# The four engines' orders of the steps of a pass, set anew

## The chip, the cores and the metric

The kernel runs on one core of one Trainium2 chip. The metric is the device time in microseconds (us) of one execution; the number given for a kernel is the median of several runs. Five engines work beside each other: TensorE (PE in the profile, with PEld for its weight loads), VectorE (DVE), ScalarE (ACT), GpSimd (POOL) and SyncE (SP, which here only issues DMAs). Each carries out its own list of instructions in order, and the lists meet only at semaphores.

## The reference, cut to what matters

Sixteen sequences of 64 tokens of width 256 go through three layers, each behind a LayerNorm and each added to its input:

```python
x = x + xattn(layernorm(x), ctx, ctx)   # 16 heads of 16, sparsemax over 256 context keys
x = x + attn(layernorm(x))              # 16 heads, window of 7 keys, softmax; K and V go through W_lat
x = x + ffn(layernorm(x))               # router: softmax, top 2 of 8 experts; gelu(x @ up) @ down
```

Sparsemax is `clip(score - tau, 0)`, with tau such that the row sums to one. All is float32.

## The kernel before, in words

The 1024 tokens are eight tiles of 128 (two sequences each). What a tile needs up to the router is cut into four stages, and the stages run as a software pipeline of eleven passes: pass k runs stage F of tile k, M of tile k-1, B of tile k-2 and C of tile k-3. Passes 3 to 7 hold all four stages; 0 to 2 fill the pipeline and 8 to 10 drain it. Behind them comes a loop over the experts, which the change leaves alone.

- **F**: LayerNorm (`stats`, `norm`), projections (`queries`, `keys`, `v0`, `v1`), the scores of 16 rows of heads (`scores0` to `scores3`, two PSUM banks each, copied out by ACT at line 558), and from the mean and spread of the scores a first guess of tau (`start0`, `start1`: eight BN_STATS of DVE at line 738, then nine small POOL operations, lines 858 to 866).
- **M**: five rounds that bring tau to its value. A round k evaluates `sum(relu(score - u))` for 16 rows, 11 on ACT (line 621) and 5 on DVE (line 751), in thirds `sumsk0`, `sumsk1`, `sumsk2`; DVE's `updatek` (lines 775 to 800) makes the next u. The first third of a round waits for that update, and `sums00` waits for both POOL guesses of the tile: `act.wait_ge(*due("start_step", t, PER["start_step"]))`. `general` (lines 806 to 810) makes a flag for rows that have not converged.
- **B**: `flag` and `tau` (DVE copies the transposed tau out as `uT`, line 672), `again0`, `weights0`, `again1`, `weights1` (lines 420 and 433: the scores once more, transposed, minus tau; DVE at line 678 and ACT at line 566 clip them out of the banks), `attend` (line 448), `out`, then the second layer: `norm2`, `qkv` (line 467), `latent`, `windows` (line 491; DVE adds the window's mask at line 706 and takes the maxima at line 710, POOL subtracts them at line 887, tile `e`), `exp2` (ACT, line 593), `sum2` (DVE's sums at line 713, then POOL's product at line 892, tile `a`).
- **C**: `turn2` (PE transposes `a`, line 503; ACT copies it out, line 599), `attend2` (line 517; ACT copies it out as `o2T`, line 604), `proj`, LayerNorm (`norm3`), `router`, `logits`.

A pass is a list of steps for each engine, in the table `ORDER`; `steps_of` goes through it and leaves out the steps of stages that have no tile in that pass. An engine carries out its part of a step only when the parts ahead of it in its own list have gone out, so the lists set which work may fill which wait. PSUM has eight banks, and which steps share one is in `BANKS`; a bank is written again only when its last content has been read, and the order of the fills is that of PE's list. So `again0` (banks 4 to 7) waits for the copy of `attend2` out of bank 6, and `windows` (banks 7, 4, 5, 6) for whatever was last put into those. DVE's `tau` first copies the flag (line 814), reads it into a register and branches, and then waits for PE's transpose into `uT`, which stands behind `again0` on PE.

SP loads the next tiles of x and of the context two tiles ahead and stores the rows of the second layer five tiles behind; its list is not part of `ORDER`. In the last passes some routing work stands ahead of named steps (`exp2`, `sum2`, `logits`).

Of the kernel before, what the change touches and what calls it, by code (L numbers as in the profile page):

```python
# [25 lines left out]
B, L, D = 16, 64, 256  # L26
# [23 lines left out]

ORDER = {
    "PE": """
        C:turn2 B:flag C:attend2 B:again0 F:stats B:tau B:weights0 F:norm B:again1 B:weights1 F:queries B:attend
        C:proj B:out F:keys B:norm2 C:router B:qkv F:scores0 F:scores1 B:latent B:windows F:scores2 C:logits F:scores3
        F:v0 F:v1""",
    "ACT": """
        C:turn2 F:stats C:attend2 M:sums00 M:sums01 B:weights0 M:sums02 F:norm M:sums10 B:weights1 M:sums11 M:sums12
        B:attend M:sums20 M:sums21 M:sums22 B:norm2 F:keys M:sums30 C:router B:qkv F:scores0 B:latent F:scores1
        M:sums31 M:sums32 F:scores2 F:scores3 B:exp2 M:sums40 M:sums41 M:sums42""",
    "DVE": """  # L60
        B:tau F:stats M:sums00 F:norm B:weights0 M:sums01 M:sums02 M:update0 B:weights1 F:queries M:sums10 M:sums11
        M:sums12 M:update1 M:sums20 C:proj B:out M:sums21 B:norm2 C:norm3 M:sums22 M:update2 B:qkv M:sums30 M:sums31
        M:sums32 B:latent F:start0 B:windows M:update3 C:logits M:sums40 B:sum2 F:start1 M:sums41 M:sums42 F:v0
        M:update4 M:general F:v1""",
    "POOL": """
        F:stats C:proj B:out C:router C:logits F:xb F:start0 B:windows B:sum2 F:start1""",
}
ORDER = {engine: [tuple(x.split(":")) for x in text.split()] for engine, text in ORDER.items()}
LAG = {"F": 0, "M": 1, "B": 2, "C": 3}
# [1294 lines left out]
```

How the kernel before makes its waits and increments, by code:

```python
        def wait_free(pe, name, t):  # L157
            before = fills_till(name, t) - 1
            if not (isinstance(before, int) and before == 0):
                pe.wait_ge(sem(f"bank{WHERE[name][0]}_free"), before)
# [137 lines left out]
        def sp_front(sp, n, i):  # L299
            t = 2 * n + i
            if not (isinstance(n, int) and n == 0):
                sp.wait_ge(*due("xb", t - 2))
                sp.wait_ge(*due("xn1", t - 2))
                sp.wait_ge(*full("k1", t - 2))
                sp.wait_ge(*full("v0", t - 2))
                sp.wait_ge(*full("v1", t - 2))
            sp.dma_start(xin[i][:, :], x_d[bass.ds(t, 1), :, :].rearrange("t p d -> p (t d)")).then_inc(sem(f"x_in{i}"), 16)
            sp.dma_start(ctxT[i][:, :, :], c_d[:, :, bass.ds(t * (BT * LC), BT * LC)]).then_inc(sem(f"ctx_in{i}"), 16)
# [2 lines left out]
        def sp_keep(sp, t):  # L312
            sp.wait_ge(*read_out("pr", t))
            sp.dma_start(sums_d[t, :, :], x2[:, :]).then_inc(sem("x_kept"), 16)
# [2 lines left out]
        def ln_stats(dve, n, x, t):  # L318
            dve.bn_stats(out=ln[n]["st"][:, :], in_=x).then_inc(sem(f"ln{n}_stats"), 1)
            dve.wait_ge(*due(f"ln{n}_stats", t))
            parted(dve)
            dve.bn_aggr(out=ln[n]["mv"][:, :], in_=ln[n]["st"][:, :]).then_inc(sem(f"ln{n}_mean"), 1)
# [1 line left out]
        def ln_rstd(pool, n, t):  # L324
            pool.wait_ge(*due(f"ln{n}_mean", t))
            parted(pool)
            pool.tensor_scalar(ln[n]["ve"][:, :], ln[n]["mv"][:, 1:2], EPS, 1.0, ALU.add, ALU.mult).then_inc(sem(f"ln{n}_var"), 1)
```

## Time and profile before

| what | value |
|---|---|
| median of 3 runs (lowest, highest) | 665.93 us (665.4, 670.72) |
| the profiled execution: its time, its span | 666.1 us, 664.3 us |
| granted TensorE clock, mean over the span | 0.799 |
| busy share of the span: PE, PEld, DVE, ACT, POOL | 74%, 61%, 55%, 53%, 26% |
| expert loop, end of the span | from 502.6 us on |

The span runs from the first to the last instruction; about 2 us of the execution lie around it. The busy shares mix three parts with different limits: the filling of the pipeline, the steady passes, and the expert loop, in which PE works almost alone. In rows of the timeline the columns are start (us from the span's start), length (us), engine, line and operation, tile written and tiles read, and in brackets the idle time of the engine ahead of it with what ended it. PE's records count each float32 matmul twice.

### The profile page before, as it was taken

The numbers are of one execution on the slowest core, as the hardware profiler recorded it, in microseconds if no ns is written. First come the engines' busy times: TensorE is split into PE (matmuls) and PEld (weight loads), VectorE is DVE, ScalarE is ACT, GpSimd is POOL, SyncE is SP. The second block draws the span as 40 slices with busy tenths as digits, with TensorE's granted clock in tenths as the row PEclk, the third lists the DMA queues.
The fourth block names the chain that finished last, engine by engine and source line by source line (L and its number), as shares of the span: only waits on it lengthen the run. The fifth ranks groups of instructions, "written<-read, shape, count | busy, mean of one in ns | idle before, by whom it ended". The sixth has DMA issues, their size and how long they took to land.

```text
span 664.3 us, 13827 instructions
## 1 busy us (share of the span) xinstructions
PE 493.6 (74%) x4612; PEld 402.2 (61%) x4612; DVE 365.4 (55%) x1416; ACT 349.6 (53%) x1139; POOL 175.0 (26%) x284
## 2 busy tenths in 40 slices
PE   1843696798797797797797775365525999998993
PEld 0522565576576675675575664354514999997993
DVE  1456779679689689779779767624440111111110
ACT  1369787787787787778778686511201111111110
POOL 3130513323313303403403501201460112221111
PEclk9866798587787778778769778687555999998997
DMA  8010420100100100693000000000221465555223
GB/s 269 2 40 1 164 77 9 33 9 1 42 10 1 41 10 2 170 302 103 1 2 9 1 3 8 1 10 0 96 90 34 138 188 159 167 143 172 42 34 79
DMA packets 35700, 44.32 MB, mean 67 GB/s; under 512 B 6528, under 2 KB 30080, under 8 KB 35616
## 3 DMA queue, kind: packets, MB, share of 16 engines
q1 hardware_dynamic: 20384, 21.83, 11.3%
q10 hardware_dynamic: 10608, 12.67, 5.7%
q0 software_dynamic: 4640, 8.99, 5.7%
q8 instruction: 33, 0.54, 0.3%
q14 instruction: 35, 0.29, 0.1%
HBM read 28.96 MB, written 15.57 MB: 67 GB/s over the span
## 4 chain that ended last, share of the span: by engine, by line
PE 39%; DVE 23%; ACT 14%; POOL 10%; issue 7%; DMA 4%; SPq 1%; POOLq 0%; ACTq 0%; DVEq 0%
ACT junk L621 11%; PE bank L1091 9%; PE bank L1101 9%; DVE junk L751 5%; PE bank L420 4%; PE bank L448 4%; DVE st_scores L738 2%; PE bank L433 2%; POOL guess L862 2%; POOL e L887 2%; PE bank L517 2%; DVE aT L678 2%; DVE q L630 2%; PE bank L369 1%; PE bank L467 1%
## 5 line engine op out<-in xcount | busy, mean ns | idle before, releaser
L621 ACT ACTIVATE junk<-scores,u_it 128x256 bf16<-128x256 f32 x440 | 217.0, 500 | 21.0 <-POOL u_it L866 11.4
L751 DVE SCALAR_TENSOR_TENSOR junk<-scores,u_it,blank 128x256 bf16<-128x256 f32 x200 | 87.9, 487 | 2.6 <-POOL u_it L866 2.5
L1107 ACT ACTIVATE scores<-bank 128x512 f32<-128x512 f32 x38 | 22.7, 597 | 126.2 <-PE bank L1091 116.0
L621 ACT ACTIVATION_READ_ACCUMULATOR junk<-scores,u_it 128x1 f32 x440 | 85.0, 193 | 0.0
L1091 PE MATMUL bank<-xn1T,wup 128*128 128x128 f32 x608 | 75.6, 286 | 4.8 <-issue 3.4
L1091 PEld LDWEIGHTS bank<-xn1T,wup 128*128 128x128 f32 x608 | 75.2, 202 | 6.4 <-issue 3.8
L1101 PE MATMUL bank<-wdn,scores 128*128 128x256 f32 x304 | 69.0, 380 | 0.3 <-DVE xn L1133 0.3
L1140 POOL DMA_INDIRECT sums<-xn,token x19 | 29.5, 1551 | 128.2 <-DVE xn L1133 128.2
L1101 PEld LDWEIGHTS bank<-wdn,scores 128*128 128x128 f32 x304 | 56.3, 190 | 7.6 <-issue 0.7
L345 PE MATMUL bank<-ident,xn 128*128 128x128 f32 x88 | 20.2, 327 | 48.9 <-DVE xn L334 38.7
L387 PE MATMUL bank<-wv,ctxT 128*128 128x256 f32 x128 | 47.8, 553 | 8.9 <-ACT scores L558 8.9
L328 POOL TENSOR_SCALAR ve<-mv 128x1 f32<-128x1 f32 x24 | 5.5, 229 | 171.7 <-DVE mv L322 171.4
L387 PEld LDWEIGHTS bank<-wv,ctxT 128*128 128x128 f32 x128 | 36.5, 292 | 22.1 <-ACT scores L558 14.0
L738 DVE BATCH_NORM_STATS2 st_scores<-scores 128x6 f32<-128x256 f32 x128 | 43.3, 411 | 10.8 <-ACT scores L558 10.0
L345 PEld LDWEIGHTS bank<-ident,xn 128*128 128x128 f32 x88 | 11.0, 158 | 60.5 <-DVE xn L334 36.6
L1125 DVE COPY xn1T<-bank 128x256 f32<-128x256 f32 x20 | 8.5, 425 | 65.6 <-PE bank L345 65.6
L558 ACT ACTIVATE scores<-bank 128x512 f32<-128x512 f32 x64 | 34.2, 607 | 13.3 <-PE bank L401 13.3
L448 PE MATMUL bank<-aT,vz 128*32 128x64 f32 x1024 | 35.4, 222 | 3.5 <-DVE aT L678 3.5
L448 PEld LDWEIGHTS bank<-aT,vz 128*32 128x32 f32 x1024 | 34.2, 109 | 5.4 <-ACT aT L566 4.1
L377 PE MATMUL bank<-ctxT,wk 128*128 128x512 f32 x64 | 32.3, 653 | 0.0
L433 PE MATMUL bank<-uT,wdn 32*128 32x256 f32 x256 | 30.0, 607 | 3.1 <-DVE uT L672 3.1
L858 POOL TENSOR_TENSOR guess<-st_scores 128x8 f32<-128x8 f32 x16 | 4.5, 281 | 104.0 <-DVE st_scores L738 104.0
(153 smaller groups left out, 881.7 us busy)
## 6 DMA issues: line engine op xcount, KB each, us to landing
lists<-blank SPq DMA_DIRECT2D x1, 8480.0 KB, 33.9
wup<-in_upT ACTq DMA_DIRECT2D x6, 1024.0 KB, 4.9
wdn<-in_downT ACTq DMA_DIRECT2D x6, 1024.0 KB, 8.6
ctxT<-in_ctxT SPq DMA_DIRECT2D x8, 512.0 KB, 3.7
xn<-lists SPq DMA_DIRECT2D x20, 128.0 KB, 2.1
wup<-in_upT POOLq DMA_DIRECT2D x2, 1024.0 KB, 8.4
wdn<-in_downT POOLq DMA_DIRECT2D x2, 1024.0 KB, 7.1
xin<-in_x SPq DMA_DIRECT2D x8, 128.0 KB, 2.0
```

Source lines behind the costliest of these rows:

```text
L345: last = nc.tensor.transpose(dst[:, c * P:(c + 1) * P], src[:, c * P:(c + 1) * P], ident[:, :])
L377: last = mm(ps(f"k{c}")[:, :], wk[:, kk, c * P:(c + 1) * P], ctxT[i][:, kk, :], start=(kk == 0), stop=(kk == KC - 1))
L387: last = mm(ps(step)[:, j * D:(j + 1) * D], ctxT[i][:, kk, m:m + P], wv[:, kk, :], start=(kk == 0), stop=(kk == KC - 1))
L433: last = mm(ps(f"t{b * G + g}")[:, c * LC:(c + 1) * LC].rearrange("p (k q) -> p k q", q=P), pick[32 * g:32 * g + 32, b * KC + c, :], uT[32 ...
L448: last = mm(ps("av")[32 * g:32 * g + 32, c * P + b * L:c * P + (b + 1) * L], vz[i][:, 2 * b + kk, par, c * P + 32 * g:c * P + 32 * g + 32] ...
L558: act.activation(flat(s_sb[i][:, b, 2 * g:2 * g + 2, :]), ps(f"s{m}")[:, :], ACT.Copy).then_inc(*emptied(f"s{m}"))
L621: last = act.activation(junk[:, b, j, :], s_sb[i][:, b, j, :], ACT.Relu, bias=u_it[:, it, b, j:j + 1], accum_out=f_it[:, it, b, j:j + 1])
L738: last = dve.bn_stats(out=st[i][:, b, j, :], in_=s_sb[i][:, b, j, :])
L751: last = dve.scalar_tensor_tensor(out=junk[:, b, j, :], in0=s_sb[i][:, b, j, :], scalar=u_it[:, it, b, j:j + 1], in1=zeros, op0=ALU.add, o ...
L1091: last = mm(bank[f // 4][:, (f % 4) * P:(f % 4 + 1) * P], wup[i][:, kk, f * P:(f + 1) * P], xeT[:, kk, :], start=(kk == 0), stop=(kk == KC ...
L1101: last = mm(bank[2][:, 0:D], hT[:, f, :], wdn[i][:, f, :], start=(f == 0), stop=(f == FC - 1))
L1140: pool.indirect_dma_start(out=sums, out_offset=bass.IndirectOffsetOnAxis(ap=token[:, 0:1], axis=0), in_=ye[:, :], in_offset=None, compute_ ...
```

## The change: the four lists of a pass

Only the table `ORDER` differs. No step is added or taken away, no code of a step changes, `BANKS` and SP's list stay as they are. The whole diff:

```diff
 ORDER = {
     "PE": """
-        C:turn2 B:flag C:attend2 B:again0 F:stats B:tau B:weights0 F:norm B:again1 B:weights1 F:queries B:attend
-        C:proj B:out F:keys B:norm2 C:router B:qkv F:scores0 F:scores1 B:latent B:windows F:scores2 C:logits F:scores3
+        C:turn2 B:flag C:attend2 B:again0 B:tau B:weights0 B:again1 F:stats B:weights1 F:norm B:attend C:proj B:out
+        F:queries F:keys B:norm2 B:qkv F:scores0 B:latent C:router B:windows F:scores1 F:scores2 C:logits F:scores3
         F:v0 F:v1""",
     "ACT": """
-        C:turn2 F:stats C:attend2 M:sums00 M:sums01 B:weights0 M:sums02 F:norm M:sums10 B:weights1 M:sums11 M:sums12
-        B:attend M:sums20 M:sums21 M:sums22 B:norm2 F:keys M:sums30 C:router B:qkv F:scores0 B:latent F:scores1
-        M:sums31 M:sums32 F:scores2 F:scores3 B:exp2 M:sums40 M:sums41 M:sums42""",
+        C:turn2 M:sums00 F:stats C:attend2 M:sums01 M:sums02 B:weights0 M:sums10 B:weights1 M:sums11 M:sums12 F:norm
+        B:attend M:sums20 M:sums21 M:sums22 F:keys B:norm2 M:sums30 M:sums31 M:sums32 B:qkv B:latent F:scores0
+        C:router F:scores1 M:sums40 F:scores2 F:scores3 B:exp2 M:sums41 M:sums42""",
     "DVE": """
-        B:tau F:stats M:sums00 F:norm B:weights0 M:sums01 M:sums02 M:update0 B:weights1 F:queries M:sums10 M:sums11
-        M:sums12 M:update1 M:sums20 C:proj B:out M:sums21 B:norm2 C:norm3 M:sums22 M:update2 B:qkv M:sums30 M:sums31
-        M:sums32 B:latent F:start0 B:windows M:update3 C:logits M:sums40 B:sum2 F:start1 M:sums41 M:sums42 F:v0
-        M:update4 M:general F:v1""",
+        B:tau M:sums00 M:sums01 B:weights0 M:sums02 F:stats M:update0 F:norm B:weights1 M:sums10 M:sums11 M:sums12
+        M:update1 M:sums20 M:sums21 M:sums22 B:out C:proj B:norm2 M:update2 M:sums30 F:queries M:sums31 M:sums32 B:qkv
+        C:norm3 M:update3 B:latent M:sums40 B:windows C:logits F:start0 M:sums41 M:sums42 B:sum2 F:start1 M:update4
+        M:general F:v0 F:v1""",
     "POOL": """
-        F:stats C:proj B:out C:router C:logits F:xb F:start0 B:windows B:sum2 F:start1""",
+        F:stats F:xb B:out C:proj C:router B:windows F:start0 C:logits B:sum2 F:start1""",
 }
```

A step that an engine has no part in (`F:stats` on PE and ACT, `C:logits` on POOL) issues nothing there.

## Rows read from the trace of the kernel before

**Rows 1.** The view by stretches; one stretch is one pass, from uT copy to copy.

```profile
core 0: us, PE busy (x) PEld busy (x) DVE busy (x) ACT busy (x) POOL busy (x), PEclk, DMA share, GB/s
...
128.00:179.70 51.70, 42.54 (x455) 32.55 (x455) 41.56 (x162) 40.08 (x139) 15.14 (x29) 0.76 0.05 17
...
281.30:332.30 51.00, 42.17 (x455) 32.27 (x455) 41.40 (x162) 40.06 (x139) 15.13 (x29) 0.77 0.51 138
...
383.10:431.30 48.20, 26.99 (x389) 22.71 (x389) 33.58 (x131) 32.38 (x116) 6.84 (x8) 0.75 0.01 4
```

**Rows 2.** The chain that ended last, where pass 6 meets pass 7: start, us, what.

```profile
324.50 0.80 DVE vz L660 x4
...
326.82 0.16 DVE far L810
...
329.13 0.39 ACT o2T L604
...
329.77 2.09 PE bank L420 x32
...
332.31 0.29 DVE uT L672
```

**Rows 3.** DVE's timeline in pass 6: uT, window masks, the update behind the maxima, BN_STATS.

```profile
281.27 0.29 DVE L672 COPY uT<-bank 128x128 f32<-128x128 f32 x1 [4.41 <-PE bank L425]
...
312.03 1.40 DVE L706 TENSOR_TENSOR a<-bank,wbias 128x256 f32<-128x256 f32 x4
...
314.70 0.17 DVE L779 TENSOR_TENSOR tmp<-f_it 128x16 f32<-128x16 f32 x1
...
316.14 1.92 DVE L799 SCALAR_TENSOR_TENSOR tmp<-tmp 128x16 f32<-128x16 f32 x1
...
320.58 2.71 DVE L738 BATCH_NORM_STATS2 st_scores<-scores 128x6 f32<-128x256 f32 x8
```

**Rows 4.** PE's timeline: pass 6, and the attend of pass 8 (no queries ahead).

```profile
289.05 2.04 PE L369 MATMUL bank<-xn1T,wq 128*128 128x128 f32 x8
...
295.38 1.13 PE L351 MATMUL bank<-wproj,o2T 128*128 128x256 f32 x4
...
297.21 3.60 PE L377 MATMUL bank<-ctxT,wk 128*128 128x512 f32 x8
...
309.46 1.12 PE L491 MATMUL bank<-klT,q 32*128 32x64 f32 x32 [1.18 <-DVE vz L698]
...
392.02 4.41 PE L448 MATMUL bank<-aT,vz 128*32 128x64 f32 x128 [1.60 <-DVE aT L678]
```

**Rows 5.** ACT's timeline in pass 6: oT, the first and last of 11 evaluations, v2T.

```profile
295.49 0.39 ACT L571 ACTIVATE oT<-bank 128x256 f32<-128x256 f32 x1 [1.86 <-PE bank L448]
295.80 0.51 ACT L621 ACTIVATE junk<-scores,u_it 128x256 bf16<-128x256 f32 x1
...
300.73 0.49 ACT L621 ACTIVATE junk<-scores,u_it 128x256 bf16<-128x256 f32 x1
...
306.36 0.60 ACT L582 ACTIVATE v2T<-bank,bqkv 128x128 f32<-128x128 f32 x2
```

**Rows 6.** POOL's timeline in pass 6: first guess (its first operation), e, a, second guess (first and last).

```profile
312.19 0.21 POOL L858 TENSOR_TENSOR guess<-st_scores 128x8 f32<-128x8 f32 x1 [9.01 <-DVE st_scores L738]
...
316.14 1.89 POOL L887 TENSOR_TENSOR e<-a,mx 128x1024 f32<-128x1024 f32 x1
320.74 1.90 POOL L892 TENSOR_TENSOR a<-e,rs 128x1024 f32<-128x1024 f32 x1 [2.71 <-DVE rs L715]
323.37 0.37 POOL L858 TENSOR_TENSOR guess<-st_scores 128x8 f32<-128x8 f32 x1 [0.73 <-DVE st_scores L738]
...
327.50 0.20 POOL L866 TENSOR_TENSOR u_it<-guess 128x8 f32<-128x8 f32 x1 [0.18 <-POOL guess L865]
```

**Rows 7.** By stretches, keys alone, passes 1 and 6: PE, PEld, granted clock, DMA.

```profile
45.50:50.60 5.10, 5.10 (x8) 1.90 (x8) 0.70 0.00 0
297.20:300.80 3.60, 3.59 (x8) 1.33 (x7) 1.00 1.13 277
```

## The prediction

> **What bounds the kernel now.** I read the view by stretches first, with one stretch for each pass [rows 1]. A full pass takes 51.0 us; in it PE, DVE and ACT are busy for 40 to 42 us and POOL for 15. No engine is full, so a pass is as long as its chain of waits. Five full passes (two of them stand in the rows) run from 128.0 to 383.1 us, 255.1 in all. Next comes the chain of waits where two passes meet [rows 2]: DVE does v0, update4 and the convergence flag, which ends at 326.98; only then does PE go on through flag and attend2, ACT copies o2T out (329.13), again0 and the transpose follow (329.77), and DVE gets uT at 332.31. DVE stands idle for 4.41 us ahead of its uT [rows 3]. Since uT opens each pass, I time the new pass from uT to uT: "+x" is x us after uT, and pass 6 (uT at 281.27) gives the values of before.
>
> **What each list changes.** No instruction comes or goes, so only waits can move the time. These edits decide:
> - ACT: `sums00` stands ahead of `attend2`. It waits for the tile's second guess on POOL, and queued behind it on ACT is o2T, for which again0, the transpose, uT and so DVE's whole pass wait.
> - POOL: `windows` (tile e) comes ahead of `start0`, and `sum2` (tile a) behind it. So guess, a and guess run one behind the other.
> - ACT: `sums31` and `sums32` come ahead of `qkv` and `latent`, for which `windows` on PE waits. DVE: `start0` falls from ahead of the window steps to behind them and behind `logits`.
> - DVE: `v0` goes behind update4 and the flag. PE: `queries` goes behind `attend`; `router` goes behind `latent`, so that `windows` also waits for ACT to copy the router's tile out of bank 5.
> - POOL: `xb` moves up, to where POOL waits for the first operation of DVE's `out`; the LayerNorm queued behind it waits for the last operation of that same step, so I put the edit at nothing. If that cover went, norm2 would be 0.7 us late, and it has over 1 us until PE is through keys.
>
> No moved step issues a DMA. SP's loads of a tile wait for xb and the projections of two tiles before, and its stores stand five tiles behind, so neither queue is short.
>
> **The new full pass, worked out.** Attend starts when DVE has clipped the last bank, as in pass 8, where no queries stand ahead of it: 392.02 - 383.1 [rows 4, 1] is +8.9. It takes 4.4, and oT comes at +13.4 (before: 295.49 - 281.27, +14.2 [rows 5]). ACT then has 11 evaluations, 5.4 us (4.93 from the first to the last, and 0.49 [rows 5]): +19.1. PE meanwhile does proj and out (295.38 to 297.21, 1.8), queries (2.0) and keys (3.6 [rows 4]): +20.8. ACT copies the second key bank and norm2's tile (0.9, my estimate from two copies of 0.6 and 0.3) and does all of round 3 (5.4): +27.1, where v2T stood at +25.1 [rows 5]. From v2T to windows on PE it took 3.1 (306.36 to 309.46 [rows 5, 4]): windows at +30.1, before at +28.2. DVE takes them 1.1 later (they last 1.1 on PE) and is done with masks and maxima 2.8 after that (312.03 to 314.8 [rows 3]): e starts at +34.0. Logits and eight BN_STATS (2.7 [rows 3]) end at +36.9. POOL takes 4.0 for a guess (312.19 to 316.14) or 4.3 (323.37 to 327.70), where DVE evaluates beside it, and 1.9 for a [rows 6]. I take 4.2 for each guess, since one now runs beside evaluations and the other beside an update: +41.1, a to +43.0, second guess to +47.3, with hand-overs +47.5. Before, it ended at +46.4 and nothing waited for it. ACT's first four evaluations (2.0) end at +49.5; o2T and the step to PE (329.13 to 329.77, 0.6), then again0 and the transpose (329.77 to 332.31, 2.5 [rows 2]) bring uT at **+52.6**.
>
> So a full pass takes 1.6 more. Without `sums00` in front, o2T would come at +47.7 (turn2 from +43.1, copied at +45.6, then attend2) and the pass would take 50.9, about as now. What the change gains elsewhere is covered by this: the flag is ready at +44.6 instead of +45.7, but PE has no use for it before turn2 ends at +45. Bounds: 52.2 with both guesses at 4.0 us; 53.2 with both at 4.3 and windows 0.3 later.
>
> Five passes: 263.0 - 255.1 = +7.9 (bounds +5.9 and +10.9). The other terms I worked out in the same way along the timelines of their passes. **Filling:** v0 and v1 now both stand between the flag and the cast in which DVE reads it, so uT of pass 2 comes 0.6 later; in that pass ACT does its whole first round (5.4) ahead of `weights0`, which puts attend 1.1 later in all, and the end of the pass costs it 1.9 more: +3.0, bounds +1 and +4. **Draining:** pass 8 has no guesses, and a comes 0.4 sooner; in pass 9 DVE does `out` ahead of `proj`, so norm2 starts 0.7 sooner: -1.1, bounds -2 and 0. The expert loop keeps its code.
>
> Sum: 7.9 + 3.0 - 1.1 = +9.8. On the profiled execution (666.1, which is 0.2 over the median of 665.93) that is 675.9: I forecast **676**, with 671 to 679 by the bounds.
>
> **A rule weighed against the rows.** In pass 6 an operation of DVE's update took 1.92 us where its neighbour took 0.17, and it began with POOL's e [rows 3, 6]; BN_STATS beside a took 2.71 for eight. The Trainium skill, "SBUF — State Buffer", section "SBUF: two separate sides", says that GpSimd and VectorE share a pair of ports under an exclusive lock: a GpSimd operation and a DVE operation with two SBUF inputs shut each other out for a whole instruction. By that rule, the trace agrees for e. The new lists put e beside logits and BN_STATS, which takes 1.75 us off DVE in a pass; it is off the path in my sum, and the first rival is the case in which it is on it.
>
> **Rivals.**
> 1. *Faster: DVE leads.* The blocked operation (1.75) and v0 (0.8 [rows 2]) leave DVE's path to the flag, and the flag is what attend2 waited for [rows 2]. If that still sets the pass, it gets shorter by 1.1 (as the flag moves above) to 2.55; at 1.9, five passes give -9.5, filling and draining about +0.5 together: **657**. It takes a second guess that ends 2 us sooner than I have it, ahead of turn2's copies. For it: the flag was last in the chain. Against it: three POOL pieces in a row are 10 us, whatever DVE saves.
> 2. *No change.* The middle of the pass runs shorter: windows 0.7 sooner and both guesses at 4.0. A pass then takes 51.5, five give +2.5, with half the cost of filling: **668**.
> 3. *Slower still: a colder PE.* Keys took 5.1 us at a granted clock of 0.70 and 3.6 at 1.00 [rows 7], a mix of 1.2 and 2.4 GHz against the higher level alone. If PE's longer waits leave keys at the lower clock, they end 1.5 later, and windows too: five times 1.5 on top of 676 is **684**.
>
> That the lists are not followed is no rival: an engine issues its list as written.
>
> **How the numbers follow.** My forecast has 0.50, rival 1 0.15, rival 2 0.23, rival 3 0.12. The range, 661 to 684, leaves out rival 1 and what lies beyond rival 3. One per cent is 6.7 us (659.3 to 672.6), about what a measurement of this kernel can tell from no change. Faster by more holds nearly all of rival 1: 0.14. Within it lie rival 2 and the low edge of my own case: 0.28. Slower is the rest: 0.58.
>
> **What would show it.** In the new trace: uT to uT near 52.6 in passes 3 to 7; ACT idle ahead of its first evaluation of a pass, released by POOL's u_it; o2T right behind four evaluations; POOL's a released by its own guess and not by DVE's reciprocal; DVE's wait for uT longer than 4.4; no update of DVE blocked by e. I am wrong if the first evaluations are done before attend2 is, if windows start near +28, or if uT comes within 51 us.

## The result, and the profile after

The changed kernel is slower: a median of 680.09 us over four runs (674.82 to 680.88) against 668.02 over four runs of the kernel before (665.4 to 670.72), a ratio of 1.0171 [1.0129, 1.0213]. In a later comparison it came out at 1.0143 [1.0073, 1.0213]. 680.09 lies inside the range of 661 to 684, but above the 671 to 679 of the forecast's own bounds. The profiled execution is one of 680.88 us, with a span of 679.1 and a mean granted clock of 0.803 (before: 664.3 and 0.799).

First the view by stretches of the changed kernel, one stretch for each pass from uT to uT, columns as in [rows 1]. These are passes 3, 4, 7 and 8.

```profile
131.40:183.20 51.80, 39.55 (x455) 30.81 (x455) 39.85 (x162) 40.01 (x139) 14.64 (x29) 0.83 0.05 17
183.20:235.40 52.20, 40.64 (x455) 31.81 (x455) 39.48 (x162) 39.24 (x136) 14.57 (x29) 0.79 0.06 17
...
340.60:394.20 53.60, 41.76 (x455) 32.97 (x455) 39.94 (x162) 41.08 (x143) 14.66 (x29) 0.79 0.01 4
394.20:444.50 50.30, 30.31 (x389) 25.17 (x389) 32.24 (x131) 30.56 (x108) 6.66 (x8) 0.67 0.01 4
```

In the full passes PE and POOL are busy for no longer than in [rows 1], ACT for at most 1 us longer, DVE for 1.5 to 2 us less. Yet the passes are longer, so most of the time lies in waits. Laid side by side by the starts of uT and of the first scatter (475.84 before, 490.35 after), the 14.8 us between the two spans fall like this: up to uT of pass 3 +3.4 (131.42 against 128.0), the five full passes +7.7 (262.8 against 255.1), from there to the first scatter +3.4 (96.2 against 92.8), the expert loop +0.3.

The chain of waits where pass 4 meets pass 5 (start, us, what) is the counterpart of [rows 2]:

```profile
225.34 1.86 POOL a L892
227.19 0.19 POOL guess L858
...
228.20 1.62 POOL guess L862
...
230.91 0.21 POOL u_it L866
...
231.56 1.66 ACT junk L621 x7
233.22 0.28 ACT o2T L604
...
233.74 1.27 PE bank L420 x32
...
235.45 0.30 DVE uT L672
```

In [rows 2] DVE's v0, update4 and flag were last. Now POOL's a and the second guess behind it are, then ACT's evaluations of `sums00`, and o2T behind those. The timeline of the same stretch gives the other ends (start, length, engine, line, operation, tiles, idle time and what ended it):

```profile
217.98 1.90 POOL L887 TENSOR_TENSOR e<-a,mx 128x1024 f32<-128x1024 f32 x1 [7.64 <-DVE mx L710]
218.03 0.17 DVE L731 TENSOR_TENSOR logits<-bank,brr 128x8 f32<-128x8 f32 x1
218.20 2.71 DVE L738 BATCH_NORM_STATS2 st_scores<-scores 128x6 f32<-128x256 f32 x8
225.29 1.90 POOL L892 TENSOR_TENSOR a<-e,rs 128x1024 f32<-128x1024 f32 x1
231.14 0.51 ACT L621 ACTIVATE junk<-scores,u_it 128x256 bf16<-128x256 f32 x1 [0.97 <-POOL u_it L866]
233.12 0.36 ACT L604 ACTIVATE o2T<-bank 128x256 f32<-128x256 f32 x1
235.45 0.29 DVE L672 COPY uT<-bank 128x128 f32<-128x128 f32 x1 [4.90 <-PE bank L425]
```

POOL's a starts with no wait right behind its own guess, where it waited 2.71 for DVE's reciprocal in [rows 6]. ACT's first evaluation is released by POOL's u_it, and o2T stands right behind the fourth evaluation. BN_STATS run beside e at 2.71 for eight, the length they had beside a [rows 3], and logits at 0.17; the blocked 1.92 is gone from DVE. A shorter block has taken its place: in passes 3, 5 and 7 the first operation of update4 (line 779) runs into the end of a and takes 0.70 to 0.78 us, against 0.22 to 0.23 in passes 4 and 6. The Trainium skill, "SBUF — State Buffer", section "SBUF: two separate sides", says that a GpSimd operation and a DVE operation with two SBUF inputs shut each other out. The trace agrees again: BN_STATS and logits read one SBUF tile each and are not held up, and line 779 reads two and is.

One thing that the sum does not have: attend. By stretches of attend alone in passes 4, 5 and 7:

```profile
192.30:196.70 4.40, 4.39 (x129) 4.31 (x129) 3.02 (x19) 3.20 (x13) 0.00 (x0) 1.00 0.02 4
244.70:250.70 6.00, 5.95 (x129) 5.88 (x130) 4.55 (x26) 3.25 (x15) 0.00 (x0) 0.70 0.01 3
349.90:356.10 6.20, 6.20 (x129) 6.11 (x129) 4.75 (x28) 3.19 (x13) 0.00 (x0) 0.66 0.01 3
```

The same 64 matmuls (128 records) take 4.4 us at a granted clock of 1.00 and 5.9 to 6.2 at 0.66 to 0.70, a mix of the levels 1.2 and 2.4 GHz. Before, all six attends of passes 2 to 7 took 4.41 to 4.43, as in pass 8 [rows 4]; now three of six are long (passes 2, 5 and 7). The timeline of PE tells the two kinds apart ahead of attend (pass 4, with its queries behind attend, and pass 7):

```profile
190.64 0.44 PE L345 MATMUL bank<-ident,xn 128*128 128x128 f32 x2
192.31 4.41 PE L448 MATMUL bank<-aT,vz 128*32 128x64 f32 x128 [1.23 <-DVE aT L678]
...
198.48 1.05 PE L369 MATMUL bank<-xn1T,wq 128*128 128x128 f32 x8
...
348.25 0.69 PE L345 MATMUL bank<-ident,xn 128*128 128x128 f32 x2
349.89 6.20 PE L448 MATMUL bank<-aT,vz 128*32 128x64 f32 x128 [0.95 <-DVE aT L678]
```

The LayerNorm's two transposes, last on PE before the wait, take 0.44 where the clock has risen by then (granted 1.00) and 0.69 where it has not (0.50).

### The profile page after: what moved, and what is told of

The parts are those of the page before. It is cut to its first block, busy times and chain, and to the rows that moved or that the text cites. A ratio compares the mean times of both kernels' runs of the same rounds, so it can differ in the third digit from the quotient of the medians.

```text
span 679.1 us, 13827 instructions
## 1 busy us (share of the span) xinstructions
PE 488.1 (72%) x4612; PEld 403.0 (59%) x4612; DVE 352.9 (52%) x1416; ACT 349.1 (51%) x1139; POOL 171.2 (25%) x284
## 4 chain that ended last, share of the span: by engine, by line
PE 43%; ACT 18%; DVE 15%; POOL 12%; issue 8%; DMA 3%; SPq 1%; POOLq 0%; DVEq 0%; ACTq 0%
ACT junk L621 12%; PE bank L1091 10%; PE bank L1101 9%; PE bank L448 6%; PE bank L420 4%; PE bank L433 4%; POOL guess L862 4%; DVE st_scores L738 3%; POOL a L892 2%; PE bank L491 2%; DVE q L630 1%; DVE aT L678 1%; ACT scores L558 1%; DMA wdn<-in_downT 1%; ACT aT L566 1%
## 5 line engine op out<-in xcount | busy, mean ns | idle before, releaser
L387 PE MATMUL bank<-wv,ctxT 128*128 128x256 f32 x128 | 45.8, 535 | 13.5 <-ACT scores L558 13.5
L387 PEld LDWEIGHTS bank<-wv,ctxT 128*128 128x128 f32 x128 | 35.1, 281 | 25.2 <-ACT scores L558 17.7
L448 PE MATMUL bank<-aT,vz 128*32 128x64 f32 x1024 | 41.0, 243 | 9.7 <-DVE aT L678 9.7
L448 PEld LDWEIGHTS bank<-aT,vz 128*32 128x32 f32 x1024 | 40.0, 123 | 12.8 <-ACT aT L566 12.8
L433 PE MATMUL bank<-uT,wdn 32*128 32x256 f32 x256 | 31.8, 639 | 3.1 <-DVE uT L672 3.1
L467 PE MATMUL bank<-xn2T,wqkv 128*128 128x128 f32 x192 | 27.8, 310 | 6.2 <-ACT xn2T L576 6.2
L678 DVE TENSOR_SCALAR aT<-bank 128x512 f32<-128x512 f32 x32 | 20.6, 686 | 22.0 <-PE bank L433 22.0
## 6 DMA issues: line engine op xcount, KB each, us to landing
xn<-lists SPq DMA_DIRECT2D x20, 128.0 KB, 2.1
xin<-in_x SPq DMA_DIRECT2D x8, 128.0 KB, 2.1
```

Of the source, the lines that this page charges most:

```text
L387: last = mm(ps(step)[:, j * D:(j + 1) * D], ctxT[i][:, kk, m:m + P], wv[:, kk, :], start=(kk == 0), stop=(kk == KC - 1))
L433: last = mm(ps(f"t{b * G + g}")[:, c * LC:(c + 1) * LC].rearrange("p (k q) -> p k q", q=P), pick[32 * g:32 * g + 32, b * KC + c, :], uT[32 ...
L448: last = mm(ps("av")[32 * g:32 * g + 32, c * P + b * L:c * P + (b + 1) * L], vz[i][:, 2 * b + kk, par, c * P + 32 * g:c * P + 32 * g + 32] ...
L467: last = mm(ps(f)[:, n * P:(n + 1) * P], wqkv[:, kk, (first + n) * P:(first + n + 1) * P], xn2T[:, kk, :], start=(kk == 0), stop=(kk == KC ...
```

## The experiments

Theories, named as in the expectations: **1**, o2T waits behind `sums00`, which waits for POOL's second guess. **2**, TensorE is colder at attend, since `queries` no longer fills the wait ahead of it. **3**, `windows` comes late, since round 3's thirds stand ahead of `qkv` on ACT and update3 and `sums40` ahead of `windows` on DVE. **4** came later. Unless another kernel is named, each is an edit of the changed kernel's lists. "Five" is passes 3 to 7 together, from uT to uT, in the profiled execution; "long" is how many attends of passes 2 to 7 took 5.6 or more, of six (all others took 4.61 or less).

| kernel | us, median | ratio to before | five | long |
|---|---|---|---|---|
| before, first profile | 665.93 | | 255.1 | 0 |
| before, second profile (b0) | 669.4, one run | | 254.7 | 0 |
| changed | 680.09 | 1.0171 [1.0129, 1.0213] | 262.8 | 3 |
| changed, again (a0) | 679.67 | 1.0143 [1.0073, 1.0213] | 260.4 | 2 |
| e1 sums00 behind attend2 | 674.24 | 1.0068 [1.0041, 1.0096] | 255.7 | 4 |
| e2 norm three times | 678.81 | 1.0133 [1.0063, 1.0203] | 262.1 | 0 |
| e3 qkv ahead of sums32 | 693.86 | 1.0379 [1.0308, 1.0451] | 272.5 | 5 |
| e4 before, sums00 ahead of attend2 | 669.14 | 1.0025 [0.9995, 1.0056] | 256.0 | 0 |
| e5 before, attend2 ahead of flag | 661.85 | 0.9900 [0.9865, 0.9935] | 248.9 | 0 |
| e6 front as before, sums00 behind | 663.06 | 0.9906 [0.9871, 0.9942] | 247.6 | 0 |
| e7 front as before, sums00 ahead | 673.62 | 1.0092 [1.0063, 1.0121] | 258.6 | 0 |
| e8 e6 with another middle | 664.59 | 0.9933 [0.9889, 0.9977] | 245.4 | 0 |
| e9 drain of before | 677.31 | 1.0150 [1.0091, 1.0209] | 261.3 | 3 |
| e10 e8 with v1 twice | 659.64 | 0.9832 [0.9776, 0.9888] | 242.6 | 0 |

**The changed kernel again (a0).**

> The changed kernel once more, as the base for the runs beside it: 675 to 681 us, uT to uT 51.8 to 53.6 us in passes 3 to 7. It also tells which of its passes have a long attend: theory 2 (the clock) expects 4.4 us in some passes and 5.4 to 6.2 in others, in every execution anew; theory 1 (the order of POOL's guesses and ACT's first evaluations) says nothing of attend.

Passes 3 to 7 took 51.7, 51.7, 51.8, 53.4 and 51.7, and only the 53.4 has a long attend (6.19; the other long one of this profile is in pass 2). So the changed lists give a pass of 51.7 to 52.2, and a pass with a long attend takes 53.3 to 53.6, 1.1 to 1.9 more.

**e1, theory 1.**

```diff
-        C:turn2 M:sums00 F:stats C:attend2 M:sums01 M:sums02 B:weights0      (ACT)
+        C:turn2 F:stats C:attend2 M:sums00 M:sums01 M:sums02 B:weights0
```

> The changed kernel with sums00 put back behind attend2 on ACT, nothing else. Theory 1 (o2T waits for four evaluations, which wait for POOL's second guess): in the changed kernel attend2 is done at 231.73 and o2T comes at 233.12, so o2T comes 1.3 us sooner in each of the passes 3 to 8, in all about 8 us: 670 to 673. Theory 2 (the time went into a colder TensorE) expects no change from this, 678 to 681. Theory 3 (windows are late because sums31 and sums32 stand ahead of qkv, and all else follows) expects that a is late as well, so that turn2 takes over at once: at most 0.5 us in a pass, 677 or more.

The timeline of e1 where pass 4 (short attend) ends, and the attend of the pass after it:

```profile
228.30 1.15 PE L517 MATMUL bank<-a2T,vz 64*32 64x64 f32 x64 [1.05 <-ACT a2T L599]
228.62 0.20 POOL L866 TENSOR_TENSOR u_it<-guess 128x8 f32<-128x8 f32 x1 [0.18 <-POOL guess L865]
229.49 0.38 ACT L604 ACTIVATE o2T<-bank 128x256 f32<-128x256 f32 x1 [1.60 <-PE bank L517]
231.61 0.29 DVE L672 COPY uT<-bank 128x128 f32<-128x128 f32 x1 [3.33 <-PE bank L425]
...
241.87 5.98 PE L448 MATMUL bank<-aT,vz 128*32 128x64 f32 x128 [0.96 <-DVE aT L678]
```

o2T now follows attend2, whatever POOL does, and the passes with a short attend take 50.0 and 49.9 instead of 51.7 to 52.2. Theory 1 holds, at 1.7 to 2.3 us a pass. The whole kernel gained 5.4 us on the changed one (674.24 against 679.67), less than the 8 expected, and is still slower than before: three of its five full passes have a long attend and take 51.9.

**e2, theory 2.** PE transposes the LayerNorm's tile three times into the same bank, so that it works up to attend.

```diff
                 transposed(ps("xnT"), xn1)
+                (the same two more times, ahead of it)
```

> The changed kernel with PE's transposes of norm done three times over into the same bank, which fills most of the 1.0 to 1.2 us in which PE idles ahead of attend. Theory 2: attend is at 4.4 us in all passes that have a stage F (passes 2 to 7), which takes off the 5 us by which it was longer in three of them: 674 to 677. Theory 1: attend's length is a by-product, and the added transposes may delay it by up to 0.3 us a pass: 680 to 682.

All six attends of passes 2 to 7 took 4.41 to 4.61: theory 2 holds for attend. But the time hardly moved, 678.81 against an expected 674 to 677. In the profiled execution pass 6 lost in a place of its own what was won (timeline of PE):

```profile
296.27 1.54 PE L345 MATMUL bank<-ident,xn 128*128 128x128 f32 x6
297.91 4.61 PE L450 MATMUL bank<-aT,vz 128*32 128x64 f32 x128
304.62 1.52 PE L351 MATMUL bank<-wproj,o2T 128*128 128x256 f32 x4 [2.10 <-issue]
```

PE stood 2.10 us behind attend in a wait that the profile gives no releaser, and proj then took 1.52 instead of 1.13 [rows 4]. What caused it is not known, nor whether the unprofiled executions have it. Pass 6 took 55.5, where its neighbours took 52.0 and 51.2.

**e3, theory 3, alone.**

```diff
-  B:norm2 M:sums30 M:sums31 M:sums32 B:qkv B:latent F:scores0 C:router F:scores1 M:sums40    (ACT)
+  B:norm2 M:sums30 M:sums31 B:qkv B:latent F:scores0 C:router M:sums32 F:scores1 M:sums40
-  M:sums30 F:queries M:sums31 M:sums32 B:qkv C:norm3 M:update3 B:latent M:sums40 B:windows   (DVE)
+  M:sums30 F:queries B:qkv C:norm3 M:sums31 M:sums32 B:latent M:update3 M:sums40 B:windows
```

> The changed kernel with the middle of the pass loosened: on ACT sums32 behind router, on DVE sums31 and sums32 behind qkv and norm3, and latent ahead of update3. Theory 3: windows start on PE at about +28.5 instead of +29.9, and e, both guesses, a and uT all come 1.2 to 1.5 us sooner in each of passes 2 to 7: 671 to 674. Theory 1 expects the same direction (the guesses start sooner), but o2T stays right behind sums00. Theory 2: no change of more than 1 us.

A miss, and the slowest kernel. The timeline of pass 5 (uT at 240.81):

```profile
270.69 1.12 PE L491 MATMUL bank<-klT,q 32*128 32x64 f32 x32 [0.69 <-DVE vz L698]
271.97 0.18 DVE L779 TENSOR_TENSOR tmp<-f_it 128x16 f32<-128x16 f32 x1 [1.43 <-issue]
274.54 1.41 DVE L706 TENSOR_TENSOR a<-bank,wbias 128x256 f32<-128x256 f32 x4
277.39 1.90 POOL L887 TENSOR_TENSOR e<-a,mx 128x1024 f32<-128x1024 f32 x1 [8.56 <-DVE mx L710]
```

PE began `windows` 14.4 us behind oT (copied at 256.26), 2.0 sooner than in the changed kernel, as meant. But update3 and `sums40` were left ahead of it on DVE, and update3 now waits for ACT's later `sums32`: DVE took the windows 3.85 us after PE had begun them, and e came 21.1 behind oT, where it came 21.2 behind it in pass 4 of the changed kernel. A step made sooner on one engine is lost if its reader's list is not changed with it. Five of six attends were long as well.

**e4, sums00 in the kernel before.**

```diff
-        C:turn2 F:stats C:attend2 M:sums00 M:sums01 B:weights0      (ACT, kernel before)
+        C:turn2 M:sums00 F:stats C:attend2 M:sums01 B:weights0
```

> The kernel before with one edit of the change alone: sums00 ahead of attend2 on ACT. There the second guess ends at 327.70 and o2T came at 329.13 of the trace of before; with four evaluations first, o2T comes at about 329.8. Theory 1 (o2T behind the evaluations): 0.6 to 0.7 us in each of six passes, 4 us more than before beside it (ratio 1.005 to 1.007). Theory 2 (a colder TensorE, from queries moved behind attend): no change, and attend at 4.4 us in every pass, since queries still stand ahead of it.

The time can't be told from that of before. The timeline of ACT shows why:

```profile
275.33 0.51 ACT L621 ACTIVATE junk<-scores,u_it 128x256 bf16<-128x256 f32 x1 [1.29 <-POOL u_it L866]
...
277.31 0.36 ACT L604 ACTIVATE o2T<-bank 128x256 f32<-128x256 f32 x1
```

With POOL's old order the second guess ends with the flag (DVE's cast starts at 275.30), and PE ends attend2 at 276.89, so o2T waits 0.4 us, less than the 0.6 to 0.7 expected. `sums00` in front costs only together with the new lists, in which POOL's three pieces run in a row and the second guess ends last. POOL's new order by itself, without the other new lists, was not run.

**e5, the flag in the kernel before.**

```diff
-        C:turn2 B:flag C:attend2 B:again0                            (PE, kernel before)
+        C:turn2 C:attend2 B:flag B:again0
-        M:sums41 M:sums42 F:v0 M:update4 M:general F:v1              (DVE, kernel before)
+        M:sums41 M:sums42 M:update4 M:general F:v0 F:v1
```

> The kernel before with two edits of its own: PE does attend2 ahead of flag, and DVE does v0 behind update4 and general. In the trace of before a2T was copied at 326.46 and attend2 waited for the flag until 327.70. If the flag sets the end of a pass, as I read the chain of before, uT comes 1.2 us sooner in six passes: 7 us less than before beside it (ratio 0.988 to 0.991). If instead something else is as late (the guess, or DVE's read of the flag, which takes 1.85 us up to the wait for uT), it gains less than 2 us.

One per cent faster than before. The timeline where pass 5 meets pass 6:

```profile
270.76 1.77 PE L517 MATMUL bank<-a2T,vz 64*32 64x64 f32 x64 [2.01 <-ACT a2T L599]
272.46 0.59 PE L410 MATMUL bank<-far,ones 128*128 128x1 f32 x2
272.58 0.39 ACT L604 ACTIVATE o2T<-bank 128x256 f32<-128x256 f32 x1 [2.23 <-PE bank L517]
275.76 0.29 DVE L672 COPY uT<-bank 128x128 f32<-128x128 f32 x1 [2.52 <-PE bank L425]
```

attend2 no longer waits for DVE's flag, as it did in [rows 2], and passes 3 to 7 take 49.7 to 50.0, 1.2 us less on the mean. The two edits, attend2 ahead of the flag and v0 behind it, were not run apart.

**e6 and e7, the front of the pass.** Both have LayerNorm and queries ahead of attend on DVE, ACT and PE, as in the kernel before, and keep the changed middle and end; e7 has `sums00` ahead of attend2, e6 behind it (as e1). e6 also puts ACT's `weights0` ahead of `sums02`, as before, which e1 and e7 do not.

```diff
-  B:tau B:weights0 B:again1 F:stats B:weights1 F:norm B:attend C:proj B:out F:queries     (PE, both)
+  B:tau B:weights0 F:stats F:norm B:again1 B:weights1 F:queries B:attend C:proj B:out
...
```

> The changed kernel with the front of the pass as before (norm, queries ahead of attend, weights0 and sums02 on ACT as before) and sums00 behind attend2; the middle and the back stay changed. Theory 1 and theory 2 together: attend is 4.4 us in every pass, o2T does not wait for evaluations, and a pass takes 49.9 us (50.0 in the run with sums00 behind attend2 where attend was short, 0.8 more for queries ahead of attend, 0.95 less since weights0 on ACT no longer waits for sums02): 6 to 9 us less than before beside it. If the middle of the pass (sums31 and sums32 ahead of qkv) is what costs, a pass stays at 51.5 to 52.5 and the run is no faster than before.

> The changed kernel with the front of the pass as before (queries directly ahead of attend on PE, norm and queries on DVE and ACT where they stood), sums00 still ahead of attend2. Theory 2: attend is 4.4 us in every pass from 2 to 7, against 5.8 to 6.2 in two or three passes of each execution of the changed kernel; attend ends 0.8 us later in the others, so passes are even at 52.3 to 52.8 and the time is 676 to 681. If attend's length has another cause, long ones stay.

With the changed kernel and e1 these make a table of two by two. Front changed: 1.0143 to 1.0171 with `sums00` ahead, 1.0068 behind. Front as before: 1.0092 and 0.9906. Either edit alone makes the kernel slower than before, and with both undone the rest of the change is a gain of about one per cent. The table is not quite clean: a part of e6's gain on e1 comes from `weights0`, as attend starts 9.1 to 9.8 us after uT in e6 and 9.9 to 10.3 in e1. e7 missed what I expected of its passes (50.8 to 52.7, not an even 52.3 to 52.8) and came out below 676. No attend of either kernel in passes 2 to 7 was long. Passes 3, 4 and 7 of e6 take 48.6 to 48.9, below the 49.9 expected. Passes 5 and 6 of e6 took 50.6; by stretches, passes 4 and 5 of e6:

```profile
177.90:226.80 48.90, 38.12 (x455) 29.63 (x455) 39.73 (x163) 40.01 (x140) 14.79 (x29) 0.89 0.07 18
226.80:277.40 50.60, 42.61 (x455) 33.17 (x455) 39.40 (x162) 39.72 (x136) 14.74 (x29) 0.77 0.11 33
```

The work is the same (x455 on PE), but PE is busy for 4.5 us more at a lower clock.

**e8, the middle, with e5 and e6.**

```diff
-        C:turn2 B:flag C:attend2 B:again0                                                  (PE)
+        C:turn2 C:attend2 B:flag B:again0
-  M:sums30 M:sums31 M:sums32 B:qkv B:latent F:scores0 C:router F:scores1 M:sums40          (ACT)
+  M:sums30 M:sums31 B:qkv B:latent F:scores0 C:router M:sums32 F:scores1 ... B:exp2 M:sums40
-  B:qkv C:norm3 M:update3 B:latent M:sums40 B:windows C:logits F:start0 M:sums41           (DVE)
+  B:qkv C:norm3 M:sums31 M:sums32 B:latent B:windows C:logits F:start0 M:update3 M:sums40
...
```

> The front of the pass as in e6 (DVE's, ACT's and PE's LayerNorm and queries ahead of attend, sums00 behind attend2), with attend2 ahead of the flag as in e5, and in the middle ACT's sums32 behind the router and DVE's update3 and sums40 behind windows, logits and start0, so that PE's windows and DVE's masks wait for less. Theory 3 (windows come late because those steps stand ahead of them): e about 1.5 us sooner after uT than the +34.7 of the changed kernel, passes of 49.0 to 49.3, all attends at 4.4 to 4.6, 10 to 12 us below the kernel before, ratio 0.982 to 0.986. Rival (once the front is right, DVE's update4 and flag set the pass, not windows): e sooner, passes no shorter than the 49.7 of e5, ratio 0.988 to 0.993. Rival 2 (a third guess in a row or update3 behind windows makes ACT wait ahead of round 4): passes over 50.5, ratio 0.995 or more.

Theory 3 holds by its place: with DVE's list changed too, e starts at +31.9 in pass 4 (+34.7 in the changed kernel). Not all of that is the middle: in e6, which has the same front, e starts at +33.0 to +34.3, so the middle is worth 1.1 us or more. But the ratio missed the 0.982 to 0.986 of theory 3, and the full passes came in two kinds that neither rival has, 47.8 to 48.4 and 50.7. The timeline of PE at the end of pass 3 and of pass 4:

```profile
164.42 3.72 PE L387 MATMUL bank<-wv,ctxT 128*128 128x256 f32 x16 [0.34 <-ACT scores L558]
172.63 3.59 PE L503 MATMUL bank<-ident,a 128*64 128x128 f32 x16 [4.50 <-POOL a L892]
177.26 1.96 PE L517 MATMUL bank<-a2T,vz 64*32 64x64 f32 x64 [1.03 <-ACT a2T L599]
...
215.08 5.41 PE L387 MATMUL bank<-wv,ctxT 128*128 128x256 f32 x16 [0.34 <-ACT scores L558]
223.31 1.91 PE L503 MATMUL bank<-ident,a 128*64 128x128 f32 x16 [2.82 <-POOL a L892]
226.39 1.15 PE L517 MATMUL bank<-a2T,vz 64*32 64x64 f32 x64 [1.17 <-ACT a2T L599]
```

From qkv up to v both passes agree to 0.02 us. Where v is fast, PE waits 4.50 us for POOL's a, and then turn2 and attend2 take 1.9 and 1.7 times as long; where v is slow, PE waits 2.82, and they are fast. The pass with the faster v is 2.9 us longer. This kernel also fills more slowly (uT of pass 3 at 131.8, before 128.0), and its pass 8 took 51.5.

**b0, the kernel before once more.**

> The kernel before once more, for its last passes. In its first profile the drain (uT of pass 8 to uT of pass 9) took 48.25 us and the attends of passes 8 and 9 4.41; the changed kernel took 50.34 there. If the changed drain is slower by its lists, this profile again shows about 48.3 there and 44.5 from the last uT to the expert loop's first scatter. If the drain of both kernels is now and then on a colder TensorE, as in the kernels e4 and e5, whose drain lists are nearly those of before (50.5), this one shows 50 to 50.5 with attends of 5.5 to 5.9 in passes 8 and 9. Passes 3 to 7: 50.7 to 51.7 by both.

By stretches, passes 3 to 7 in one and pass 8:

```profile
125.80:380.50 254.70, 209.21 (x2275) 159.59 (x2275) 207.37 (x810) 200.59 (x687) 75.69 (x145) 0.78 0.17 46
380.50:433.10 52.60, 31.85 (x389) 26.91 (x389) 33.76 (x132) 32.51 (x116) 6.84 (x8) 0.63 0.01 4
```

The full passes agree with the first profile to 0.4 us. Pass 8, 48.2 at a clock of 0.75 in [rows 1], took 52.6 at 0.63, with an attend of 6.02, and from uT of pass 8 to the first scatter it took 98.2 us, against 92.8 in the first profile and 96.2 in the changed kernel. So the unchanged lists spread more there, from one execution to the next (5.4 us), than the two kernels differ. The changed kernel's second profile (a0) has 94.9, so the mean of two is 95.5 in either kernel.

**e9, the drain alone.** In passes 8 to 10 ACT, DVE and POOL follow the lists of the kernel before (ACT's `router` behind `latent`, as PE's list asks).

> The changed kernel, in whose passes 8 to 10 ACT, DVE and POOL have the lists of the kernel before (PE keeps its changed list, and ACT copies the router's tile behind latent, as PE's list asks). If the lists of the drain cost the 3.4 us that the changed kernel lost between the last two uT and the experts, it comes out 3 to 4 us below the changed kernel, ratio to the kernel before 1.008 to 1.012, and uT of pass 8 to uT of pass 9 takes 48.2 to 48.6. If that loss is a colder TensorE that the lists do not set, the drain takes 50.0 to 50.6 with an attend of pass 9 over 5.4, and the ratio stays at 1.013 to 1.018.

From uT of pass 8 to the first scatter it took 96.7 us, no less than the 96.2 with the changed lists, and pass 8 took 49.6, outside both expectations. The ratio is that of the changed kernel. So nothing here shows that the lists of the drain cost 3.4 us, though with a spread of 5.4 between two profiles it can't be excluded. One gain lies outside that stretch: the list of pass 8 begins ahead of its uT, now with `sums00` behind attend2, and pass 7 took 50.5.

**e10, theory 4: the wait ahead of turn2 makes it cold.**

```diff
-                for j in range(2):                       (v0 and v1 on PE, in e8)
+                for j in (0, 1, 0, 1)[:2 + 2 * b]:       (v1's matmuls twice)
```

> e8 with v1's eight matmuls done twice on PE, the second time over the first (1.86 us more of PE's work in each of passes 0 to 7; the values are the same). In e8's profile the five full passes fall into two kinds that are alike up to v: where v ran at 3.72, PE then waited 4.50 us for POOL's a, turn2 took 3.59, attend2 1.96, and the pass 50.65; where v took 5.2 to 5.4, PE waited 2.82, turn2 took 1.91, attend2 1.15, and the pass 47.8 to 48.4. Theory 4 (the wait ahead of turn2 makes it cold): with v1 twice the wait is 2.7 or less, turn2 takes 1.91 in each of passes 3 to 7 and every one of them lasts 47.8 to 48.5, five of them some 240 us; against e8's profile (245.4) that is 5 us less, and the time comes out at 657 to 660, ratio 0.980 to 0.988. Rival (the clock of turn2 comes from elsewhere, or v1's second time only delays DVE's copy): some passes still at 50.6 with turn2 at 3.59, or all passes longer than 48.5; ratio 0.991 to 0.998.

The timeline of PE at the end of pass 6 and of pass 7:

```profile
307.67 5.45 PE L387 MATMUL bank<-wv,ctxT 128*128 128x256 f32 x24 [0.34 <-ACT scores L558]
315.88 1.91 PE L503 MATMUL bank<-ident,a 128*64 128x128 f32 x16 [2.76 <-POOL a L892]
...
364.06 2.38 PE L503 MATMUL bank<-ident,a 128*64 128x128 f32 x16 [2.77 <-POOL a L892]
```

The wait ahead of turn2 is 1.1 to 2.8 us in every full pass. Turn2 takes 1.91 in passes 3 to 6, which take 48.1 to 48.5; in pass 7 it takes 2.38, attend2 1.96, and the pass 49.5. More work on PE made the kernel faster: 0.9832, the fastest of all (e8, in another comparison, 0.9933). Theory 4 holds in the main, but its five passes (242.6) came 2.6 us over what I wrote, and pass 7 was cold behind the same wait as pass 6. Over passes 2 to 7 of all fourteen profiles, all 70 turn2 behind a wait of 1.4 us or less take 1.91, all five behind 4.5 us or more take 3.1 to 3.6, and of nine behind 2.7 to 3.6 us five take 1.91 and four 2.4 to 3.6. So the wait settles it at both ends, but not in between.

## Why the prediction was right, and where not

**The full passes: the order was the mechanism, and a second cause hid in the sum.** I forecast +7.9 for five passes and they took +7.7, each 52.6 by the forecast and 52.56 on the mean. That agreement is in part chance: in the second profile of the changed kernel (a0) they took 260.4, +5.3, below my lower bound of +5.9. The three passes with a short attend took 51.8 to 52.2, some +1.0 over [rows 1] where I had +1.6; the two with a long one took 53.3 and 53.6. If all five had been short, the sum would be +4.8; long attends gave the other 2.9. Of the timetable, pass 4 (uT at 183.24) shows attend at +9.1 (forecast +8.9), v2T at +26.1 (+27.1), windows at +29.9 (+30.1), e at +34.7 (+34.0), the second guess done at +47.9 (+47.5), and the four evaluations at +49.9 (+49.5). v2T came sooner because `queries`, which I took at 2.0 from [rows 4], ran in 1.05 behind attend. e came later although windows did not, as windows took 1.98 on PE in this pass instead of 1.12. I took 2.5 for again0 and the transpose from [rows 2]; they took 1.7 in this pass, as again0 ran in 1.27 instead of 2.09. So uT comes at +52.2, and several errors of up to 1 us cancel in it.

**The chain through POOL and sums00** came as forecast, and e1, and e7 against e6, show it. Each point that I named for it is in the trace: ACT's wait for u_it, a behind its own guess, o2T behind four evaluations, DVE's uT waiting 4.7 to 5.9 us, no update blocked by e. The wait for uT is a weak sign, as it was 4.1 to 4.9 us in the passes of the kernel before. And e4 shows that `sums00` alone costs nothing I can measure, so the price is that of `sums00` together with the other new lists.

**"Without sums00 in front a pass would take 50.9, about as now"** was too long. It took 50.0 in e1, where attend is short, and 48.6 to 50.6 in e6 where also the front is that of before. The change holds a gain of about one per cent, which two of its edits more than cancel. Rival 1 had that gain and its price (9.5 us; e6 is 6.3 below before by its ratio), but as an alternative to the loss and not as a part beneath it; and e5 shows that a gain of that size, with attend2 no longer waiting for the flag, can be had in the kernel before by moving two steps.

**Rival 3, a colder PE,** named the right mechanism in the wrong place. Keys took 3.60 in all full passes, at either front, as in [rows 7] at a clock of 1.00. It was attend that lost, where `queries` no longer stands ahead of it. I moved attend 0.8 us sooner for that very edit, and took its 4.4 from pass 8 [rows 4], where no queries stand ahead of it either and PE waits 1.60. That row was one of two kinds: in the second profile of before the same attend took 6.02 behind a wait of 1.58. `queries` ahead of attend had been the place where the clock rose: in the first profile of before it took 1.36 to 2.08 us there in passes 2 to 7, behind attend 1.05.

**The step that failed is the draining,** -1.1 by the forecast and +3.4 measured. The working went along one execution whose drain was short. In it pass 8 took 48.2; in the second profile of before it took 52.6, and across all kernels 48.2 to 52.6. From b0's drain (98.2) the changed one (96.2) is 2.0 shorter, from the first profile's 3.4 longer, and e9 shows no gain from the old lists. So -1.1 can neither be confirmed nor refuted; what was wrong was its bounds of -2 to 0, which took no account of how the term itself varies. Those 4.5 us are most of the 5.0 between the sum for the profiled execution (675.9) and the profiled 680.88. Of the 4.1 between 676 and the median, 2.1 are not the change at all: the kernel before gave 665.93 ahead of the forecast and 668.02 in the comparison.

**Filling** was +3.4, forecast +3.0, but uT of pass 2 came 0.3 sooner instead of 0.6 later, and pass 2 cost 3.7, of which its long attend (5.78) is 1.4. This term varies too: uT of pass 3 comes at 128.0 and 125.8 in the two profiles of before, and at 131.4 and 132.7 in the two of the changed kernel. By the means of two, filling cost +5.2, the full passes +6.7 and draining nothing, against +3.0, +7.9 and -1.1. So filling lies above its bounds of +1 to +4, and the forecast total fits better than its parts.

**What stays open.** What sets whether the clock has risen by the transposes: again1 ahead of them takes 2.09 in both kinds, and `weights1` 1.71 to 1.96 in the one and 1.96 in the other. Behind transposes at 0.69, three attends of twenty were short all the same; in e1 all six came behind 0.69 and a wait of 0.96, four long and two short. What decides the clock of turn2 behind waits of 2.7 to 3.6 us. And what made e2's pause of 2.10 us ahead of proj.

## What to carry to other kernels

When a list is set anew, follow each engine's new first item to what it waits for, and look at what stands behind it: a wait for POOL placed ahead of one short copy cost 1.7 to 2.3 us a pass, and only together with the other new lists, in which POOL's second guess ends last. Work that looks idle off the chain, such as projections ahead of attend or v ahead of turn2, can keep TensorE's clock up for the work behind it, so a gap made on PE is to be priced with the slower of the durations seen, not the faster. And a term read from one execution needs a second one before its bounds are written down.

## What the runs showed of the hardware

- **An attend is short where the clock has risen ahead of it.** In the five profiles without queries or more transposes ahead of attend (changed, a0, e1, e3, e9; PE waits 0.95 to 1.23 us there), ten attends of passes 2 to 7 stand behind transposes of 0.44 to 0.55 us and all ten are short; twenty stand behind 0.69, and 17 of them take 5.7 to 6.2 us. In the nine profiles in which PE works closer up to attend (before, b0, e2, e4 to e8, e10; waits of 0.8 us or less), none of 54 is long.
- **The faster matmuls led to the slower pass.** In e8, v in 3.72 us left a wait of 4.50 and turn2 at 3.59; v in 5.41 left 2.82 and turn2 at 1.91. The Trainium skill, "TensorE: Matmul & The Clock Gate", section "Part 1: The HAM clock gate (the "warmup" mystery)", says that TensorE's clock is at its lower or its higher level by how busy it has been of late; for turn2 the trace agrees, with 3.59 us at a granted clock of 0.50 and 1.91 at 1.00 for the same sixteen transposes.
- **The same program's pass 8 took 48.2 or 52.6 us**, at granted clocks of 0.75 and 0.63, and those 4.3 us are more than the whole difference between the two profiled executions of the kernel before (666.1 and 669.4), as the second one filled 2.2 us faster.
